# The second attention pass of a graph network: additions spread over VectorE's turn, sums of two groups in PSUM, one bank each for transposed one-hots and queries

**Profile.** One profiled execution on the slowest core, in us unless ns is written; L12 is line 12 of the kernel. 1 busy time (PEld: TensorE's weight loads), 2 busy tenths in 40 slices (PEclk: granted clock), 3 DMA queues, 4 the chain that ended last, 5 costly groups with the idle time before them and its releaser, 6 DMA issues. The chain is left out here.

```text
span 10974.1 us, 147019 instructions
## 1 busy us (share of the span) xinstructions
PE 5804.8 (53%) x30636; PEld 5149.7 (47%) x30637; DVE 7960.1 (73%) x23145; ACT 2785.9 (25%) x9334; POOL 6855.7 (62%) x6962
## 2 busy tenths in 40 slices
PE   4444444448888788887644444444435344444441
PEld 4344444447777677776643333333334333333331
DVE  3787787778888888888766666666666666666666
ACT  0344334434444444444300111111110000000000
POOL 1777777766666666666400777777760577777772
PEclk7666666667777777777765555555556555555555
DMA  4787877862222222222300222222240222222223
GB/s 114 210 234 229 238 225 232 233 192 80 78 77 78 78 78 78 78 78 77 78 12 18 53 53 53 53 53 53 53 49 21 45 53 53 53 53 53 53 53 39
DMA packets 827643, 1011.22 MB, mean 92 GB/s; under 512 B 387306, under 2 KB 654150, under 8 KB 827129
## 3 DMA queue, kind: packets, MB, share of 16 engines
q0 software_dynamic: 276992, 682.58, 25.3%
q1 hardware_dynamic: 550087, 323.95, 10.2%
q10 hardware_dynamic: 434, 3.15, 0.1%
HBM read 756.59 MB, written 252.59 MB: 92 GB/s over the span
## 5 line engine op out<-in xcount | busy, mean ns | idle before, releaser
L1421 POOL DMA_INDIRECT c_g<-ltab,c_rec x3520 | 3341.6, 949 | 1986.2 <-issue 998.1
L1454 PE MATMUL c_psA<-c_g,c_hot 128*128 128x128 f32 x7040 | 1822.3, 441 | 2673.0 <-DVE c_hot L1499 2673.0
L1454 PEld LDWEIGHTS c_psA<-c_g,c_hot 128*128 128x128 f32 x7040 | 1567.6, 328 | 2927.8 <-DVE acc L1496 2860.8
L976 POOL DMA_INDIRECT a_g<-kvtab,a_row x1760 | 1837.4, 1044 | 1163.3 <-ACT a_row L984 722.4
L525 POOL DMA_INDIRECT acc<-kvtab,ks x1664 | 1670.5, 1004 | 506.8 <-issue 499.8
L1474 DVE SCALAR_TENSOR_TENSOR c_junk<-iota,c_rec,regA 128x128 f32<-128x128 f32 x3520 | 1031.3, 349 | 1044.0 <-DMA c_g<-ltab,c_rec 1043.8
L1496 DVE TENSOR_TENSOR acc<-acc,c_psA 128x128 f32 x3520 | 995.8, 283 | 543.8 <-issue 503.9
L1499 DVE TENSOR_SCALAR c_hot<-iota,c_rec,c_gate 128x128 f32<-128x128 f32 x3520 | 1225.0, 350 | 0.0
L1429 ACT COPY c_rec<-records 128x8 f32 (+1 forms) x880 | 173.1, 197 | 3975.9 <-DVE c_hot L1499 3964.2
L597 PE MATMUL e_psT<-ident,e_rec 128*96 128x128 f32 x1664 | 383.1, 392 | 953.5 <-ACT e_rec L548 953.5
L1007 ACT ACTIVATE a_wv<-a_g,a_wv 128x64 f32<-128x64 f32 x3520 | 881.3, 332 | 0.0
(11 more groups left out here) (212 smaller groups left out, 9112.5 us busy)
## 6 DMA issues: line engine op xcount, KB each, us to landing
kvtab<-acc SPq DMA_DIRECT2D x416, 512.0 KB
c_g<-ltab,c_rec POOLq DMA_INDIRECT x3520
e_rec<-in_edge_attr SPq DMA_DIRECT2D x103, 512.0 KB
a_g<-kvtab,a_row POOLq DMA_INDIRECT x1760
acc<-kvtab,ks POOLq DMA_INDIRECT x1664
ltab<-s_trow SPq DMA_DIRECT2D x28, 451.5 KB
kvtab<-n_kv SPq DMA_DIRECT2D x14, 899.5 KB
a_cut<-breaks SPq DMA_DIRECT2D x440, 4.0 KB
```

Source lines behind the costliest of these rows:

```text
L976: nc.gpsimd.indirect_dma_start(out=g[r][:, j, :], out_offset=None, in_=kvtab2, in_offset=bass.IndirectOffsetOnAxis(row[r][:, j:j + 1].bitc ...
L1421: nc.gpsimd.indirect_dma_start(out=g[r][:, j, :], out_offset=None, in_=ltab, in_offset=bass.IndirectOffsetOnAxis(rec[r][:, j, 0:1].bitcast ...
L1454: m = nc.tensor.matmul(psA[r][:, j * D:(j + 1) * D], hot[r % 2][:, j, :], g[r][:, j, 0:D], start=True, stop=True)
```

**Timings so far.**

| what | value |
|---|---|
| time, median of 3 (lowest to highest) | 10,973.54 us (10,973.03 to 10,974.89) |
| the profiled execution's own time; its span | 10,975.86 us; 10,974.1 us |
| share of the span that is busy: PE, PEld, DVE, ACT, POOL | 53%, 47%, 73%, 25%, 62% |
| second attention pass, 2,700 to 5,200 us: PE, DVE, ACT, POOL busy | 2,034, 2,210, 1,182, 1,536 us of 2,500 |
| granted TensorE clock there (1.0 is 2.4 GHz) | 0.77 |
| turns from 3,600 to 4,600 us | 147, or 6.80 us each |
| ScalarE's wait for the sums (L994) there | 281.9 us in 147 turns, mean 1.92; single turns 1.25, 2.02 to 2.19, 2.59 us |
| granted clock of the sums in three turns | 0.53, 0.56, 0.50 |

**Task.**

```python
# layer 0: attention over 212,500 edges sorted by their destination; 12,500 nodes, 2 heads of 64
alpha = sum(q[dst] * (k[src] + e), axis=-1) / sqrt(64)
m = segment_max(alpha, dst)
ex = exp(alpha - m[dst])
a = ex / (segment_sum(ex, dst) + 1e-16)
out = segment_sum((v[src] + e) * a, dst) + x @ Wskip + bskip
# then layernorm(x + out), two gated graph convolutions, layernorm
```

**Modification.** VectorE's turn is put in another order: the differences first, then the additions of the group three back, one or two at a time between the products, the reduction, the two scans and the next one-hots. The PSUM tile for the sums is doubled, so that `sum_up` waits for the additions of two groups back instead of one. To make room, the transposed one-hots and the queries have one bank each instead of two. On TensorE `turn_back` goes behind `sum_up`, and three of its four products become transposes.

```diff
-    psT = [ps(f"psT{k}") for k in range(2)]
-    psQ = [ps(f"psQ{k}") for k in range(2)]
-    psS, psM = ps("psS"), ps("psM")
-    psA = ps("psA", 1024)
+    psT, psQ, psS, psM = ps("psT"), ps("psQ"), ps("psS"), ps("psM")
+    psA = [ps(f"psA{k}", 1024) for k in range(2)]
...
-            used(pe, hotT_ready, q - 1)      # turn_hot
+            used(pe, hotT_ready, q)
...
-            used(pe, qk_ready, q - 1)        # query
+            used(pe, qk_ready, q)
...
-            used(pe, scanned, q)             # turn_scores
+            used(pe, prefix_ready, q)
...
-            for j in range(4):
-                nc.tensor.matmul(m_slot[:, j, :], top_[r % 2][:, j * P:(j + 1) * P], c["ident"][0:HEADS, 0:HEADS], start=True, stop=True)
+            nc.tensor.matmul(m_slot[:, 0, :], top_[r % 2][:, 0:P], c["ident"][0:HEADS, 0:HEADS], start=True, stop=True)
+            for j in range(1, 4):
+                nc.tensor.transpose(m_slot[:, j, :], top_[r % 2][:, j * P:(j + 1) * P], c["ident"][0:HEADS, 0:HEADS])
...
-            if is_loop(q) or q >= 1:
-                pe.wait_ge(added, 5 * q + 1)
+            if is_loop(q) or q >= 2:
+                pe.wait_ge(added, 5 * q - 4)
...
         def body(q, r, k):                   # TensorE
             if live(q + 1):
                 query(q + 1, (r + 1) % 8)
-            if live(q - 1):
-                turn_back(q - 1, (r - 1) % 8)
             if live(q):
                 turn_scores(q, r)
             if live(q - 2):
                 sum_up(q - 2, (r - 2) % 8)
+            if live(q - 1):
+                turn_back(q - 1, (r - 1) % 8)
             if live(q + 3):
                 turn_hot(q + 3, (r + 3) % 8)
...
         def body(q, r, k):                   # VectorE
+            p, old = (r - 1) % 8, (r - 3) % 8
             if live(q - 3):
                 bs = buckets(q - 3)
-            if live(q):
-                scores(q, r, k)
-            if live(q - 1):
-                p = q - 1
-                maxima(p, (r - 1) % 8, p // 2 if isinstance(p, int) else 4 * k + (r - 1) // 2)
             if live(q - 2):
                 differences(q - 2, (r - 2) % 8)
+            if live(q):
+                products(q, r, k)
             if live(q - 3):
-                add(q - 3, (r - 3) % 8, bs)
+                dve.wait_ge(alpha_ready, q - 2)
+                add(q - 3, old, bs, 0)
+                add(q - 3, old, bs, 1)
+            if live(q):
+                scores(q, r)
+            if live(q - 3):
+                add(q - 3, old, bs, 2)
+            if live(q - 1):
+                prefixes(q - 1, p, (q - 1) // 2 if isinstance(q, int) else 4 * k + (r - 1) // 2)
+            if live(q - 3):
+                add(q - 3, old, bs, 3)
+            if live(q - 1):
+                maxima(q - 1, p)
+            if live(q - 3):
+                add(q - 3, old, bs, 4)
             if live(q + 3):
                 one_hot(q + 3, (r + 3) % 8)
```

More of the change, by code:

```diff
@@ L946, in used, with sums @@
             eng.wait_ge(s, value)
-    def sums(j):
-        return psA[:, 256 * j:256 * j + (VW if j == 0 else HEADS * HW)]
+    def sums(r, j):
+        return psA[r % 2][:, 256 * j:256 * j + (VW if j == 0 else HEADS * HW)]
     m_slot = psM[:, 0:4 * HEADS].rearrange("p (t h) -> p t h", h=HEADS)
@@ L989, in turned_hot @@
                 act.wait_ge(qg_ready, q - 1)
-            nc.scalar.copy(hotT[r % 2][:], psT[r % 2][:]).then_inc(hotT_ready, 1)
+            nc.scalar.copy(hotT[r % 2][:], psT[:]).then_inc(hotT_ready, 1)
         def alphas(q, r):
             act.wait_ge(sum_ready, q + 1)
-            nc.scalar.activation(alpha[r % 2][:], psA[:, HEADS * HW:VW], ACT.Copy, bias=1.0, scale=1.0).then_inc(alpha_ready, 1)
+            nc.scalar.activation(alpha[r % 2][:], sums(r, 0)[:, HEADS * HW:VW], ACT.Copy, bias=1.0, scale=1.0).then_inc(alpha_ready, 1)
         def weights(q, r):
@@ L1030, in turn_hot @@
             pe.wait_ge(hot_ready, q + 1)
-            used(pe, hotT_ready, q - 1)
+            used(pe, hotT_ready, q)
             for j in range(4):
-                m = nc.tensor.transpose(psT[r % 2][:, j * P:(j + 1) * P], hot[r][:, j, :], c["ident"][:])
+                m = nc.tensor.transpose(psT[:, j * P:(j + 1) * P], hot[r][:, j, :], c["ident"][:])
             m.then_inc(hot_turned, 1)
@@ L1041, in query @@
             for j in range(4):
-                m = nc.tensor.matmul(psQ[r % 2][:, j * D:(j + 1) * D], hotT[r % 2][:, j * P:(j + 1) * P],
+                m = nc.tensor.matmul(psQ[:, j * D:(j + 1) * D], hotT[r % 2][:, j * P:(j + 1) * P],
                                      q_all[:, bass.ds(bs[j], 1), :].rearrange("p o d -> p (o d)"), start=True, stop=True)
@@ L1063, in sum_up @@
             pe.wait_ge(wv_ready, q + 1)
-            if is_loop(q) or q >= 1:
-                pe.wait_ge(added, 5 * q + 1)
+            if is_loop(q) or q >= 2:
+                pe.wait_ge(added, 5 * q - 4)
             for j in range(4):
                 n = VW if j == 0 else HEADS * HW
-                m = nc.tensor.matmul(sums(j), hot[r][:, j, :], wv[r % 2][:, j, 0:n], start=True, stop=True)
+                m = nc.tensor.matmul(sums(r, j), hot[r][:, j, :], wv[r % 2][:, j, 0:n], start=True, stop=True)
             m.then_inc(sum_ready, 1)
@@ L1095, in one_hot, with products @@
                                     c["iota"][:].unsqueeze(1).broadcast_to([P, 4, P]), ALU.is_equal).then_inc(hot_ready, 1)
-        def scores(q, r, k):
+        def products(q, r, k):
             dve.wait_ge(gathered[r], 64 * k + 64)
@@ L1100, in scores @@
             dve.wait_ge(qg_ready, q + 1)
-            nc.vector.tensor_tensor(kk[:], g[r][:, :, 0:D], psQ[r % 2][:].rearrange("p (t d) -> p t d", d=D), ALU.mult).then_inc(qk_ready, 1)
+            nc.vector.tensor_tensor(kk[:], g[r][:, :, 0:D], psQ[:].rearrange("p (t d) -> p t d", d=D), ALU.mult).then_inc(qk_ready, 1)
+        def scores(q, r):
             dve.wait_ge(qk_ready, q + 1)
@@ L1104, in scores, with prefixes @@
                                     AX.X, ALU.add).then_inc(score_ready, 1)
-        def maxima(q, r, twos):
+        def prefixes(q, r, twos):
             now, last = prefix[r % 2], prefix[(r + 1) % 2]
@@ L1113, in maxima @@
             nc.vector.tensor_tensor_scan(now[:], cut[r % 2][:, 0:RUN], psS[0:HEADS, 0:RUN], last[:, RUN - 1:RUN], ALU.add, ALU.max).then_inc(prefix_ready, 1)
+        def maxima(q, r):
+            now, last = prefix[r % 2], prefix[(r + 1) % 2]
             dve.wait_ge(prefix_ready, q + 1)
@@ L1127, in buckets, with add @@
             return bs
[L1129 to L1133, removed]
-                dve.wait_ge(added, 5 * q + 1 + n)
[L1135 to L1141, removed]
+        def add(q, r, bs, n):
+            j = max(0, n - 1)
+            if n < HEADS:
+                dve.wait_ge(added, 5 * q + 1)
+                at = acc[:, bass.ds(bs[0], 1), n * HW:(n + 1) * HW].rearrange("p o w -> p (o w)")
+                m = nc.vector.scalar_tensor_tensor(at, at, alpha[r % 2][:, n:n + 1], sums(r, 0)[:, n * HW:(n + 1) * HW], ALU.mult, ALU.add)
+            else:
+                dve.wait_ge(added, 5 * q + 1 + n)
+                at = acc[:, bass.ds(bs[j], 1), :].rearrange("p o w -> p (o w)")
+                m = nc.vector.tensor_tensor(at, at, sums(r, j), ALU.add)
+            m.then_inc(added, 1)
```

**Predicted.** The prediction took the TensorE and ScalarE ring to bound the second attention pass: 6.85 us at half clock, 5.75 at full, 6.6 likeliest. Saving 0.2 us x 440, about 88 us, it gave 10,890 us, range 10,740 to 11,010.

**After the run.** The edit saved 3.6% of the run time.

The changed kernel takes 10,574.44 us (median of 4 runs, 10,561.52 to 10,581.83) against 10,973.28 us before (by now a median of 4 runs too): a ratio of 0.9636, 95% interval 0.9619 to 0.9653, 399 us less. The forecast was 10,890 us.

What follows compares the result with a forecast made beforehand.

Steps and rivals of the forecast that it cites:

- VectorE sets the turn before the change, and its waits between additions go: Second attention pass: VectorE works nearly without a gap, 6.80 us per turn; 0.63 us of waiting between five additions goes.
- The estimate of 5.8 us for VectorE's new turn: Second attention pass: VectorE's turn falls from 6.80 to 5.8 us, but that isn't the new turn.
- Some three quarters of the turns have their sums at half clock: TensorE's sums, read from ScalarE's mean wait of 1.92 us between 1.25 and about 2.1; makes 6.6 us a turn likeliest.
- the ring: TensorE and ScalarE, sums to next sums, with turn_back added: 6.85 us at half clock, 5.75 at full, 6.6 likeliest.
- the forecast's own sum: Second attention pass: turns of 6.85 us at half and 5.75 us at full clock, three quarters at half: 6.6 us.
- The ring through sums, one-hots, copy and weights: TensorE and ScalarE: 6.04 us of work, plus 0.75 for turn_back and 0.06 between copy and weights: 6.85 us at half clock.
- Three products turned into transposes take `turn_back` from 1.06 to about 0.75 us: TensorE's turn_back, now in the ring behind the sums: ten passes at 1.06 us full clock become seven, about 0.75 us.
- The forecast's strongest case against itself: TensorE's clock at half in nearly every turn: turn_back about 1.0 us, ring 7.05 us, kernel 11,080 us; slower had 0.19.

**Why the time fell by more than was forecast.**

The change made the kernel 399 us faster, 10,973 to 10,574 us; 10,890 us was forecast. The main cause of the outcome is VectorE's shorter turn: with its old order alone restored the kernel took 10,920.6 us, 346 us more, and VectorE waited for TensorE only 10 us in 1,000 there. That turn can be used only while TensorE runs at full clock (2.4 GHz; the other level is half, 1.2 GHz), and the change brought that about as well, the granted clock of this pass going from 0.77 to 0.93. The forecast had the first and missed the second.

- *VectorE sets the turn before the change, and its waits between additions go.* Right. Their idle time fell from 92.1 to 2.0 us in 1,000 us. The estimate of 5.8 us for VectorE's new turn was near: 5.59 us in a turn at full clock, 5.7 us on average in a run whose clock was held at 0.99 by useless transposes. From start to start the five additions take 0.97 us of a turn where they took 1.92. The Trainium skill, "VectorE: DVE Perf Modes", section "The DRAIN you can't avoid", reports a row of copies as equally long with a semaphore behind each and with one at the end. It doesn't say that a copy waits for the one before; the additions here did, and for them the measurement decides: 0.63 us a turn of idle time was gone once other work stood between them.

- *Some three quarters of the turns have their sums at half clock, so the ring (the steps of TensorE and ScalarE that lead from one group's sums to the next) takes 6.6 us.* This step failed, and it is the main miss. That share was read from the kernel before, by ScalarE's mean wait for the sums (1.92 us), and carried over to a kernel with other waits and more turns. After the change this wait is 250.9 us in 170 turns, a mean of 1.48 us, and 1.2 to 1.3 us long in 132 of them: read the same way, a fifth to a quarter of the turns. With that share the forecast's own sum gives 6.0 us a turn and some 10,610 to 10,640 us, so this term carries 250 to 280 of the 316 us that the forecast was off. The clock was 0.93, about 14% of the time at half if it has two levels, and the mean turn 5.88 us. The clock is a result of the schedule, not an input to it. The changed kernel with four products in `turn_back` again ran at 0.75 and took 10,993 us; with three transposes of the identity, which nothing reads, put into a wait of TensorE, it ran at 0.94 and took 10,721 us, with more work done. The Trainium skill, "TensorE: Matmul & The Clock Gate", section "What's actually happening", puts it as "the default state is throttled, and activity releases the throttle"; these two runs agree.

- *The ring through sums, one-hots, copy and weights limits the new turn.* Wrong ring. In a turn at half clock the weights were ready 0.32 us before the sums began. The trace shows another ring, closed by the single bank of the queries: differences, products, 0.75 us to the queries, scores, sums, `turn_back`, differences, 7.25 us at half clock where I had priced 6.85. I hadn't asked what one bank instead of two would hold up. No run put the second bank back; TensorE works for 6.66 of the 7.25 us, so it could save at most 0.59 us of such a turn. At full clock this ring has room for a wait of 0.60 us on VectorE, so VectorE sets the 5.59 us.

- *Three products turned into transposes take `turn_back` from 1.06 to about 0.75 us.* Right as a price (0.68 us measured, or 0.12 to 0.13 us for each of three passes), wrong as a weight. With four products and the useless transposes, so at full clock, the common turn is 5.96 us instead of about 5.6, which fits 0.36 us. But with the four products restored in the changed kernel the whole gain was lost (10,993 us), because the turn then settled at about 6.8 us with the clock low (0.50 to 0.65) through queries, scores and most of the sums. Of those 419 us, 272 came back with the useless transposes, at most 40 of them by queries that start earlier and the rest by the clock; the 147 left, at nearly the changed kernel's clock (0.94 against 0.93), are near 0.36 x 440 = 158.

- *The forecast's strongest case against itself: the clock stays at half, `turn_back` stretches to 1.0 us, the ring takes 7.05 us (its terms add up to 7.10) and the kernel 11,080 us.* It didn't happen to this kernel. The one with four products came near it in time (clock 0.75, 10,993 us, no gain at all), but otherwise: its `turn_back` ran at full clock, and the queries, scores and sums were slow.

The parts of the change depend on one another. Besides the two above, letting the sums wait again for all additions of the group before gave 11,131 us, and putting `turn_back` ahead of scores and sums again gave 11,329 us (one run each), both slower than before the change. The savings can't be added up part by part.

Open: why the clock holds through waits of 0.81 and 0.60 us in most turns of the changed kernel and falls behind one of 0.99 us with four products. The runs show that work in the wait changes it, not by what rule. So how the change raised the clock isn't shown; the runs show that it takes both VectorE's new order (0.69 without it) and the three transposes (0.75 without them). Nor was it tried what fills the 0.75 us between products and queries; the trace has a register load of 0.33 us there.

**What to carry to other kernels.**

Price a schedule at both levels of TensorE's clock, and don't carry a clock from the old schedule into the new one: here three passes a turn decided between a mean turn of 5.9 and one of 6.8 us. When an edit to TensorE costs far more than its passes, read the granted clock stretch by stretch and put harmless work into the longest wait before looking for a longer path. Dependent short instructions on VectorE are better spread between long independent ones, but then check each bank given up and each order that the early instructions need.

**What the hardware showed beyond that.**

The busy share of TensorE doesn't tell its clock. The changed kernel was 74% busy at 0.93, the one with four products 85% busy at 0.75, and the one with the sums' old wait, at 7.14 us a turn, 66% busy at 0.87:

```profile
3600.00:4600.00 1000.00, 662.09 (x4340) 518.33 (x4341) 781.65 (x1681) 435.74 (x1961) 529.01 (x561) 0.87 0.26 74
```

A releaser can be the wrong one of two. The profile puts the queries' wait of 0.81 us down to the copy of the one-hots; yet in the half-clock turn the queries began at 4,001.67, before that copy ended (4,001.18 + 0.59), and in both kinds of turn they come 0.74 to 0.78 us behind the products.
